# High and low halves of the mixer's operands in f16, scaled by 256, in place of f32r

## The chip, the cores and the metric

One Trainium2 chip, all 8 cores. Each core runs the same program on two of the sixteen sequences, and holds all of the weights; the cores do not talk to each other. The metric is the device time in microseconds (us) of the slowest core.

## What is computed

Two post-norm layers on x of shape (16, 1024, 256). The first is the mixer, a gated linear recurrence:

```python
u = x @ Wi.T + bi
g = sigmoid(x @ Wg.T + bg)
h[t] = g[t] * h[t-1] + (1 - g[t]) * u[t]
x = layernorm(x + h @ Wo.T + bo)
```

The second routes each token to some of 8 experts by the cosine of token and expert vectors. q, k and v are sums of the projections of the chosen experts, causal attention with one head of 128 follows, and the output is the sum of the chosen experts' output projections with the routing weights:

```python
q, k, v = (einsum('tc,ecd,te->td', x, w, m) for w in (q_proj, k_proj, v_proj))
x = layernorm(x + einsum('td,edc,te->tc', attention(q, k, v), o_proj, m * routing))
```

All of it is wanted nearly at f32 accuracy, so each matmul is done with operands split into a high and a low half, in three passes: high by high, low by high, high by low.

## The kernel before

The work of a core is cut into chunks of tokens. The 2 x 1024 tokens are four units of 512; unit 0 is two chunks of 256 tokens (chunks 0 and 1), and units 1 to 3 are chunks 2, 3 and 4. For each chunk c the mixer has these steps (m and k count the two halves of 128 channels):

- `x_split c k`: ScalarE rounds the transposed input to the high half `xh` (L893), and VectorE (L1097), or for chunks 1 and 2 GpSimd (L1413), makes the low half `xl` as the difference.
- `gate c m` and `inp c m`: TensorE, `project`, six matmuls each (2 k x 3 passes), with 256 moving columns for chunks 0 and 1 and 512 for the others. The weights `wr` are the stationary operand (high and low made once by `w_prep`: ScalarE L861, VectorE L1045).
- `tanh c m` on ScalarE (L902, L909, L911), `scan_in` (L1105, L1107) and `scan` (L1124) on VectorE make the hidden state `hbuf`. `h_split` writes its halves into the same `xh` (ScalarE L918) and `xl` (VectorE L1134).
- `x1_sum c g`: TensorE, one matmul that adds the output bias from `bo_rows` (L714) and 12 matmuls with 256 moving columns, where `xh` and `xl` are stationary. Chunks 0 and 1 have one such step, chunks 2 to 4 have two.
- `x1_add` (VectorE L1143, L1146), `ln` (VectorE L1157, GpSimd L1420 and L1422) and `ln_apply` (VectorE L1164) finish the first layer.

Then the router (`logits`, `route_mask`, `mask_turn`, which sends the mask through a DRAM tensor, and `mask_load`) gives masks. `mask c e` (VectorE L1285) multiplies the tokens with the mask of expert e, and `qkv g e o` (TensorE, L664, names `xm,wqkv`) adds up the projections. Attention (`score`, `exp`, `p_turn`, `pv`) and `o_proj` follow. All of these already have f16 halves.

Each engine walks one hand-written list of steps, `STEPS`, and issues its part of each step in that order; semaphores tie the engines together. The mixer's steps stand between those of the second layer. For example `qkv 0 6 0 | inp 3 1` and, later, `qkv 0 7 2 | ... | qkv 1 0 1`. TensorE meets `gate` and `inp` of chunk 3 between 36 and 53 us, `x1_sum 3` from 73 to 78 us, `gate` and `inp` of chunk 4 from 108 to 123 us and `x1_sum 4` from 129 to 133 us. After that the mixer is over.

A helper `passes` issues every three-pass matmul, so all of them have line L664, and the names of the operands tell them apart: `xh,wr` and `xl,wr` with `wr` stationary are `gate` and `inp`; `wr,xh` and `wr,xl` are `x1_sum`.

Of the kernel before, what the change touches and what calls it, by code (L numbers as in the profile page):

```python
# [380 lines left out]
def rglru_moe(nc, x, xt, wig, small, bo, gates, sim, q_proj, k_proj, v_proj, o_proj, out):  # L381
# [3 lines left out]
    with ExitStack() as ctx:  # L385
# [15 lines left out]
        wr = sb("wr", [P, 2, 3, KC, C], f32r)  # L401
# [76 lines left out]
        bo_pair, downs = bo_rows[0:2, 0:C], bo_rows[0:2, C:C + P]  # L478
# [30 lines left out]
        def free_signal(*step):  # L509
            return sem(FREED[step][0])  # L510
# [150 lines left out]
        def _(pe):  # L661
# [46 lines left out]
            def x1_sum(c, g):  # L708
                u, at, _ = chunk(c)
                bank_ready(pe, ("x1_sum", c, g))  # L710
                if (c, g) == (0, 0):
                    pe.wait_ge(sem("cleared"), 11)
                    pe.wait_ge(sem("bo_split"), 2)
                pe.matmul(bank_of("x1_sum", c, g), lhsT=downs, rhs=bo_pair.unsqueeze(1).to_broadcast([2, 2, C]), start=True, stop=False)  # L714
                wait(pe, "hl_ready", KC * (c + 1))
                if c == 0:
                    pe.wait_ge(sem("out_w_split"), 1)
                for t in range(2):
                    tok = slice(at.start + (2 * g + t) * P, at.start + (2 * g + t + 1) * P)
# [138 lines left out]
        def _(act):  # L858
            def w_prep(n):
                act.wait_ge(sem(f"w_loaded{n}"), 16)  # L860
                act.activation(wr[:, 0, n, :, :].rearrange("p k c -> p (k c)"), w_raw[:, n, :, :].rearrange("p k c -> p (k c)"),  # L861
                               ACT.Copy).then_inc(sem("w_high"), 1)

            def biases():

                act.wait_ge(sem("bias_loaded"), 16)
                act.activation(bias_gh[:, :], bias_ig[:, 1, :], ACT.Copy, scale=0.5).then_inc(sem("bias_halved"), 1)

# [26 lines left out]
            def tanh(c, m):  # L895
                u, tok, _ = chunk(c)
                if c == 0:
                    act.wait_ge(sem("bias_halved"), 1)

                wait(act, "scanned", KC * (c - 1) + m + 1 if u else 0)  # L900
                bank_full(act, "gate", c, m)
                act.activation(gbuf[:, m, tok], bank_of("gate", c, m)[:, 0:tok.stop - tok.start], ACT.Tanh, bias=bias_gh[:, m:m + 1],  # L902
                               scale=0.5).then_inc(free_signal("gate", c, m), 1)
                bank_read(act, "gate", c, m)

                if u >= 2:
                    wait(act, "scanned", KC * c + m)
                    wait(act, "vbuf_free", VBUF_USES[c, m])
                act.activation(vb(c, m)[:, tok], gbuf[:, m, tok], ACT.Identity, bias=roots[:, 0:1], scale=-0.5).then_inc(sem("inv_gate"), 1)  # L909
                if c >= ACT_GATES:  # L910
                    act.activation(gbuf[:, m, tok], gbuf[:, m, tok], ACT.Identity, bias=roots[:, 0:1], scale=0.5).then_inc(sem("gates_by_scalar"), 1)  # L911
# [124 lines left out]
        def _(dve):  # L1036
# [5 lines left out]
            def w_prep(n):  # L1042
                dve.wait_ge(sem("w_high"), (2, 1, 3)[n])
                high, low = (wr[:, s, n, :, :].rearrange("p k c -> p (k c)") for s in range(2))
                dve.tensor_tensor(low, w_raw[:, n, :, :].rearrange("p k c -> p (k c)"), high.bitcast(f32), ALU.subtract).then_inc(  # L1045
                    sem("out_w_split" if n == OUT_W else "w_split"), 1)
# [45 lines left out]
            def x_split(c, k):  # L1092
# [4 lines left out]
                dve.tensor_tensor(xl[:, u % 2, k, tok], x_raw(u)[:, k, tok], xh[:, u % 2, k, tok].bitcast(f32),  # L1097
                                  ALU.subtract).then_inc(sem(xl_made(c)[0]), 1)

            def scan_in(c, m):  # L1100
# [6 lines left out]
                dve.scalar_tensor_tensor(vb(c, m)[:, tok], bank_of("inp", c, m)[:, 0:tok.stop - tok.start], bias_ig[:, 0, m:m + 1],  # L1107
# [20 lines left out]
            def h_split(c, m):  # L1128
# [5 lines left out]
                dve.tensor_tensor(xl[:, u % 2, m, tok], hbuf[:, m, tok], xh[:, u % 2, m, tok].bitcast(f32),  # L1134
                                  ALU.subtract).then_inc(sem("hl_ready"), 1)

            def x1_add(c, g):
# [5 lines left out]
                dve.tensor_tensor(two, bank_of("x1_sum", c, g), two, ALU.add).then_inc(free_signal("x1_sum", c, g), 1)  # L1143
# [237 lines left out]
        def _(pool):  # L1381
# [25 lines left out]
            def x_split(c, k):  # L1407
# [5 lines left out]
                pool.tensor_tensor(xl[:, u % 2, k, tok], x_raw(u)[:, k, tok], xh[:, u % 2, k, tok].bitcast(f32),  # L1413
# [68 lines left out]
```

## Time and profile before

| | us |
|---|---|
| median of 3 runs (261.22 to 291.74) | 261.96 |
| the profiled execution, its own time | 262.85 |
| its span on the slowest core (core 4) | 261.1 |
| spans of the other cores | 257.5 to 260.0 |

| engine | busy us of core 4 | share |
|---|---|---|
| PE (TensorE matmuls) | 247.6 | 95% |
| PEld (TensorE weight loads) | 159.1 | 61% |
| DVE (VectorE) | 206.3 | 79% |
| ACT (ScalarE) | 113.4 | 43% |
| POOL (GpSimd) | 69.6 | 27% |

A matmul is pipelined: its duration in the profile is longer than the distance to the next one's start. So the pace of a run of matmuls is read as the difference of two starts divided by their count. A busy share near 100% of VectorE, on the other hand, means that it truly has no room.

### The profile page before, as it was taken

How to read it: one execution, taken by the hardware profiler on the slowest of the kernel's cores; microseconds unless marked ns; L12 is line 12 of the kernel's file. 1: busy time of each engine (PE TensorE's matmuls, PEld its weight loads, DVE VectorE, ACT ScalarE, POOL GpSimd, SP SyncE). 2: the span in 40 equal slices, each digit the busy share in tenths (PEclk: the TensorE clock that was granted, in tenths of full speed). 3: DMA queues.
4: the chain of work that ended last, by engine and by line, in shares of the span. 5: the costliest groups of instructions: out<-in, count | busy, mean ns of one | idle time of the engine just before them, and what ended most of it. 6: DMA issues, size and time to landing. Idle time of an engine off the chain costs nothing.

```text
span 261.1 us, 4747 instructions; the slowest of 8 cores (257.5 to 261.1 us)
## 1 busy us (share of the span) xinstructions
PE 247.6 (95%) x1657; PEld 159.1 (61%) x1657; DVE 206.3 (79%) x478; ACT 113.4 (43%) x247; POOL 69.6 (27%) x111
## 2 busy tenths in 40 slices
PE   8999899999999999999999999899999999999880
PEld 2686668889885445655464544445677677667530
DVE  3689999999899995468978997399985654966784
ACT  2765834425013420073334524044434648457842
POOL 5245120330002200031020412033445124416565
PEclk9999999999999999999999999999999999999996
DMA  4987980063050156050042754200233200445202
GB/s 109 225 234 169 236 277 3 3 148 88 11 161 3 30 115 159 1 120 0 4 90 61 104 97 86 110 4 11 60 35 78 83 0 0 123 90 95 80 0 80
DMA packets 45149, 22.11 MB, mean 85 GB/s; under 512 B 29252, under 2 KB 42822, under 8 KB 45126
## 3 DMA queue, kind: packets, MB, share of 16 engines
q1 hardware_dynamic: 45126, 21.81, 35.3%
q8 instruction: 13, 0.21, 0.3%
q14 instruction: 10, 0.08, 0.1%
HBM read 12.86 MB, written 2.13 MB: 57 GB/s over the span
## 4 chain that ended last, share of the span: by engine, by line
PE 66%; DVE 12%; DMA 7%; issue 6%; ACT 3%; POOL 3%; SPq 1%; POOLq 0%; DVEq 0%; ACTq 0%
PE banks L664 65%; DMA p<-w_mixer 3%; DMA mk<-mask_rows 2%; POOL side L1440 2%; DMA v<-vs 2%; DVE xm L1285 1%; DVE x L1350 1%; PE banks L714 1%; DMA mask_rows<-maskt 1%; DVE wqkv L1090 1%; DVE x L1358 1%; POOL rs L1450 1%; DVE st L1146 1%; DVE ps L1309 1%; ACT x L1025 1%
## 5 line engine op out<-in xcount | busy, mean ns | idle before, releaser
L664 PE MATMUL banks<-xm,wqkv 128*128 128x256 f16 (+1 forms) x864 | 134.3, 309 | 0.7 <-DVE xm L1285 0.7
L664 PEld LDWEIGHTS banks<-xm,wqkv 128*128 128x128 f16 x864 | 83.3, 98 | 45.4 <-issue 2.9
L1440 POOL TENSOR_TENSOR side<-side,tmp 128x256 f32<-128x256 f32 x48 | 38.2, 796 | 105.7 <-ACT tmp L1017 102.9
L664 PE MATMUL banks<-wo_e,a 128*128 128x512 f16 x192 | 47.7, 379 | 0.0
L1285 DVE TENSOR_TENSOR xm<-x1t,mk 128x2048 f16<-128x2048 f16 (+1 forms) x40 | 40.0, 1012 | 3.8 <-DMA mk<-mask_rows 3.8
L1350 DVE SCALAR_TENSOR_TENSOR x<-banks,cw,x 128x256 f32<-128x256 f32 x64 | 30.8, 481 | 6.5 <-PE banks L664 4.6
L1017 ACT ACTIVATE tmp<-banks,cw 128x256 f32<-128x256 f32 x48 | 20.6, 468 | 19.7 <-issue 17.0
L664 PEld LDWEIGHTS banks<-wo_e,a 128*128 128x128 f16 x192 | 18.1, 98 | 16.4 <-issue 0.6
L664 PE MATMUL banks<-xh,wr 128*128 128x512 f32 (+1 forms) x80 | 22.7, 370 | 0.6 <-POOL xl L1413 0.6
L967 ACT ACTIVATE p<-banks,negmax 128x128 f32<-128x128 f32 (+7 forms) x16 | 11.8, 738 | 22.4 <-DVE negmax L1302 21.2
L1420 POOL TENSOR_TENSOR vp<-mv,epsilons 128x4 f32<-128x4 f32 (+1 forms) x5 | 1.4, 278 | 70.0 <-DVE mv L1157 70.0
L1302 DVE TENSOR_REDUCE negmax<-banks 128x1 f32<-128x128 f32 (+7 forms) x16 | 12.0, 752 | 6.3 <-PE banks L800 6.3
L664 PEld LDWEIGHTS banks<-xh,wr 128*128 128x128 f32 x80 | 13.3, 188 | 3.9 <-POOL xl L1413 1.0
L1017 ACT ACTIVATE side<-banks,cw 128x256 f32<-128x256 f32 x16 | 7.5, 468 | 18.6 <-PE banks L664 11.8
L1309 DVE TENSOR_TENSOR ps<-p,ps 128x512 f16<-128x512 f32 (+3 forms) x22 | 12.3, 561 | 3.6 <-ACT ps L979 3.6
L664 PE MATMUL banks<-qk 128*128 128x512 f16 (+3 forms) x72 | 14.1, 326 | 0.4 <-DVE x L1350 0.4
L664 PE MATMUL banks<-xl,wr 128*128 128x512 f32 (+1 forms) x40 | 14.0, 350 | 0.0
L664 PE MATMUL banks<-pt,v 128*128 128x128 f16 (+3 forms) x126 | 13.0, 257 | 0.8 <-DMA v<-vs 0.8
L664 PE MATMUL banks<-wr,xh 128*128 128x256 f32 x64 | 12.5, 293 | 0.0
L664 PEld LDWEIGHTS banks<-pt,v 128*128 128x128 f16 x126 | 9.2, 98 | 5.3 <-DMA v<-vs 1.3
L979 ACT ACTIVATE ps<-p 128x512 f16<-128x512 f32 (+3 forms) x22 | 11.0, 508 | 0.5
L918 ACT ACTIVATE xh<-hbuf 128x512 fp32r<-128x512 f32 (+1 forms) x10 | 5.4, 544 | 13.1 <-DVE hbuf L1124 7.9
(151 smaller groups left out, 305.2 us busy)
## 6 DMA issues: line engine op xcount, KB each, us to landing
mk<-mask_rows SPq DMA_DIRECT2D x12, 256.0 KB, 5.1
x<-x SPq DMA_DIRECT2D x3, 512.0 KB, 8.6
y<-x SPq DMA_DIRECT2D x3, 512.0 KB, 2.9
xm<-q_proj SPq DMA_DIRECT2D x2, 512.0 KB, 10.9
xm<-k_proj SPq DMA_DIRECT2D x2, 512.0 KB, 12.5
pt<-v_proj SPq DMA_DIRECT2D x2, 512.0 KB, 9.1
x_late<-xt SPq DMA_DIRECT2D x4, 256.0 KB, 6.6
pt<-o_proj SPq DMA_DIRECT2D x1, 1024.0 KB, 15.1
```

Source lines behind the costliest of these rows:

```text
L664: r = pe.matmul(dst, lhsT=w, rhs=m, start=first and n == 0, stop=last and n == len(pairs) - 1)
L714: pe.matmul(bank_of("x1_sum", c, g), lhsT=downs, rhs=bo_pair.unsqueeze(1).to_broadcast([2, 2, C]), start=True, stop=False)
L918: act.activation(xh[:, u % 2, m, tok], hbuf[:, m, tok], ACT.Copy).then_inc(sem("hh_ready"), 1)
L967: act.activation(p32[:, j % 2, 0:w], bank_of("score", b, j)[:, 0:w], ACT.Exp, bias=negmax[:, g:g + 1], accum_out=psums[:, g:g + 1]).then_i ...
L979: act.activation(ps[:, j % 2, keys, 0, :], p32[:, j % 2, cols].rearrange("p (n k) -> p n k", n=n), ACT.Copy).then_inc(sem("ph_made"), 1)
L1017: act.activation(dst, bank_of("o_proj", b, j, part)[:, i * C:(i + 1) * C], ACT.Copy, scale=cw[:, j, 2 * part + i:2 * part + i + 1]).then_i ...
L1025: act.activation(x1[:, g, :], x1[:, g, :], ACT.Identity, bias=centre[:, g:g + 1], scale=1.0).then_inc(sem("y_centred"), 1)
L1285: dve.tensor_tensor(xm[:, e, :, tok], x1t[:, u % X1T_RING, :, tok], mk[:, e // 2, e % 2, tok].unsqueeze(1).to_broadcast([P, 2 * KC, tok.st ...
L1302: dve.reduce_max(negmax[:, g:g + 1], bank_of("score", b, j)[:, 0:w], AX.X, negate=True).then_inc(sem("max_found"), 1)
L1309: dve.tensor_tensor(ps[:, j % 2, keys, 1, :], p32[:, j % 2, cols].rearrange("p (n k) -> p n k", n=n), ps[:, j % 2, keys, 0, :], ALU.subtra ...
L1350: dve.scalar_tensor_tensor(x1[:, NT * b + j, :], bank_of("o_proj", b, j, part)[:, i * C:(i + 1) * C], cw[:, j, 2 * part + i:2 * part + i + ...
L1440: pool.tensor_tensor(side[:, j % 2, :], side[:, j % 2, :], tmp[:, n % TMP_RING, :], ALU.add).then_inc(sem("side_added"), 1)
```

## The change

The operands of the mixer's matmuls (`wr`, `xh`, `xl`) become f16 tensors. The number, order and shapes of the matmuls stay. The weights are multiplied by 256 (`UP`) before they are split, x and the hidden state are not, so the sums in PSUM are 256 times as large. The factor is taken back (`DOWN`) in the operations that read PSUM: in the scale of the tanh; for `inp` in the factor of the inverted gate with which it is multiplied, for which the bias of `inp` is scaled up by one more ScalarE operation of 128x2; and for `x1_sum` in a `scalar_tensor_tensor` in place of the `tensor_tensor` of `x1_add`. The row `downs` (1/256) that multiplied the output bias becomes a row of ones. GpSimd has one more memset ahead of everything. No step is moved.

```diff
-        wr = sb("wr", [P, 2, 3, KC, C], f32r)
+        wr = sb("wr", [P, 2, 3, KC, C], f16)
-        xh = sb("xh", [P, 2, KC, HT], f32r)
-        xl = sb("xl", [P, 2, KC, HT], f32r)
+        xh = sb("xh", [P, 2, KC, HT], f16)
+        xl = sb("xl", [P, 2, KC, HT], f16)
...
# ScalarE
             def w_prep(n):
-                               ACT.Copy).then_inc(sem("w_high"), 1)
+                               ACT.Copy, scale=UP).then_inc(sem("w_high"), 1)
             def biases():
                 act.activation(bias_gh[:, :], bias_ig[:, 1, :], ACT.Copy, scale=0.5).then_inc(sem("bias_halved"), 1)
+                act.activation(bias_up[:, :], bias_ig[:, 0, :], ACT.Copy, scale=UP).then_inc(sem("bias_halved"), 1)
             def tanh(c, m):
                 if c == 0:
-                    act.wait_ge(sem("bias_halved"), 1)
+                    act.wait_ge(sem("bias_halved"), 2)
-                               scale=0.5).then_inc(free_signal("gate", c, m), 1)
+                               scale=0.5 * DOWN).then_inc(free_signal("gate", c, m), 1)
-                act.activation(vb(c, m)[:, tok], gbuf[:, m, tok], ACT.Identity, bias=roots[:, 0:1], scale=-0.5).then_inc(sem("inv_gate"), 1)
+                act.activation(vb(c, m)[:, tok], gbuf[:, m, tok], ACT.Identity, bias=half_down[:, 0:1], scale=-0.5 * DOWN).then_inc(sem("inv_gate"), 1)
...
# VectorE
             def w_prep(n):
-                dve.tensor_tensor(low, w_raw[:, n, :, :].rearrange("p k c -> p (k c)"), high.bitcast(f32), ALU.subtract).then_inc(
+                dve.scalar_tensor_tensor(low, w_raw[:, n, :, :].rearrange("p k c -> p (k c)"), UP, high, ALU.mult, ALU.subtract).then_inc(
             def x_split(c, k):
-                dve.tensor_tensor(xl[:, u % 2, k, tok], x_raw(u)[:, k, tok], xh[:, u % 2, k, tok].bitcast(f32),
+                dve.tensor_tensor(xl[:, u % 2, k, tok], x_raw(u)[:, k, tok], xh[:, u % 2, k, tok],
             def scan_in(c, m):
-                dve.scalar_tensor_tensor(vb(c, m)[:, tok], bank_of("inp", c, m)[:, 0:tok.stop - tok.start], bias_ig[:, 0, m:m + 1],
+                dve.scalar_tensor_tensor(vb(c, m)[:, tok], bank_of("inp", c, m)[:, 0:tok.stop - tok.start], bias_up[:, m:m + 1],
             def h_split(c, m):
-                dve.tensor_tensor(xl[:, u % 2, m, tok], hbuf[:, m, tok], xh[:, u % 2, m, tok].bitcast(f32),
+                dve.tensor_tensor(xl[:, u % 2, m, tok], hbuf[:, m, tok], xh[:, u % 2, m, tok],
             def x1_add(c, g):
-                dve.tensor_tensor(two, bank_of("x1_sum", c, g), two, ALU.add).then_inc(free_signal("x1_sum", c, g), 1)
+                dve.scalar_tensor_tensor(two, bank_of("x1_sum", c, g), DOWN, two, ALU.mult, ALU.add).then_inc(free_signal("x1_sum", c, g), 1)
...
# GpSimd
-            pool.memset(downs, DOWN).then_inc(sem("cleared"), 1)
+            pool.memset(half_down[:, :], 0.5 * DOWN).then_inc(sem("cleared"), 1)
+            pool.memset(units, 1.0).then_inc(sem("cleared"), 1)
             def x_split(c, k):
-                pool.tensor_tensor(xl[:, u % 2, k, tok], x_raw(u)[:, k, tok], xh[:, u % 2, k, tok].bitcast(f32),
+                pool.tensor_tensor(xl[:, u % 2, k, tok], x_raw(u)[:, k, tok], xh[:, u % 2, k, tok],
```

## Rows read from the trace of the kernel before

**Rows 1.** Page, chain that ended last: shares of the span by engine

```profile
PE 66%; DVE 12%; DMA 7%; issue 6%; ACT 3%; POOL 3%; SPq 1%; POOLq 0%; DVEq 0%; ACTq 0%
```

**Rows 2.** Groups with shapes apart, PEld: count, busy us, mean ns of one, idle before

```profile
L664 PEld LDWEIGHTS banks<-xm,wqkv 128*128 128x128 f16 x864 | 83.3, 98 | 45.4 <-issue 2.9 <-DVE xm L1285 0.9
...
L664 PEld LDWEIGHTS banks<-xh,wr 128*128 128x128 f32 x80 | 13.3, 188 | 3.9 <-POOL xl L1413 1.0 <-DVE wr L1045 0.5 <-DVE x1t L1175 0.4
```

**Rows 3.** Timeline of TensorE: start us, us, line, operation, count; chunk 3

```profile
51.23 0.73 PE L664 MATMUL banks<-xh,wr 128*128 128x512 f32 x2
...
52.74 11.96 PE L664 MATMUL banks<-xm,wqkv 128*128 128x256 f16 x108
64.54 0.75 PE L664 MATMUL banks<-sn,x1t 128*128 128x8 f16 x24
...
73.16 0.39 PE L714 MATMUL banks<-bo_rows 2*128 2x512 f16 x1
...
74.99 1.49 PE L664 MATMUL banks<-xm,wqkv 128*128 128x256 f16 x12
```

**Rows 4.** Timeline of TensorE, chunk 4 and an f16 stretch of 512 columns

```profile
91.13 9.23 PE L664 MATMUL banks<-xm,wqkv 128*128 128x512 f16 x42
100.19 0.75 PE L664 MATMUL banks<-sn,x1t 128*128 128x8 f16 x24
...
107.67 0.81 PE L664 MATMUL banks<-wo_e,a 128*128 128x512 f16 x3
...
111.77 1.46 PE L664 MATMUL banks<-xm,wqkv 128*128 128x512 f16 x6
...
114.48 2.12 PE L664 MATMUL banks<-wo_e,a 128*128 128x512 f16 x9
...
121.78 0.72 PE L664 MATMUL banks<-xh,wr 128*128 128x512 f32 x2
...
123.27 2.76 PE L664 MATMUL banks<-xm,wqkv 128*128 128x512 f16 x12
...
129.59 0.38 PE L714 MATMUL banks<-bo_rows 2*128 2x512 f16 x1
...
133.37 1.47 PE L664 MATMUL banks<-wo_e,a 128*128 128x512 f16 x6
```

**Rows 5.** Timeline of VectorE: two waits for TensorE, and two masks

```profile
17.34 0.69 DVE L1143 TENSOR_TENSOR x<-banks,x 128x512 f32<-128x512 f32 x1 [0.66 <-PE banks L664]
...
47.45 0.69 DVE L1143 TENSOR_TENSOR x<-banks,x 128x512 f32<-128x512 f32 x1 [0.30 <-PE banks L664]
...
57.18 1.28 DVE L1285 TENSOR_TENSOR xm<-x1t,mk 128x1024 f16<-128x1024 f16 x2
```

**Rows 6.** Groups with shapes apart, VectorE

```profile
L1172 DVE TENSOR_TENSOR xs<-x,xs 128x1024 f16<-128x1024 f32 x3 | 3.7, 1219 | 1.1 <-ACT xs L927 1.1
```

**Rows 7.** Timeline of GpSimd, head of the kernel

```profile
12.28 0.72 POOL L1413 TENSOR_TENSOR xl<-xm,xh 128x256 fp32r<-128x256 f32 x1 [0.47 <-ACT xh L893]
16.55 2.52 POOL L1413 TENSOR_TENSOR xl<-xm,xh 128x512 fp32r<-128x512 f32 x2 [3.55 <-ACT xh L893]
19.25 0.23 POOL L1420 TENSOR_TENSOR vp<-mv,epsilons 128x2 f32<-128x2 f32 x1 [0.17 <-DVE mv L1157]
```

**Rows 8.** Timeline of ScalarE, head of the kernel

```profile
9.29 0.19 ACT L867 ACTIVATE bias_gh<-bias_ig 128x2 f32<-128x2 f32 x1
9.39 0.40 ACT L875 ACTIVATE a<-p 2x256 f16<-2x256 f32 x1
```

**Rows 9.** Page, DMA issues: KB each, median us from issue to landing

```profile
x<-x SPq DMA_DIRECT2D x2, 256.0 KB, 9.9
```

**Rows 10.** Chain that ended last, in order of time: start us, us, what

```profile
147.13 1.22 DVE negmax L1302
...
158.39 2.00 DMA mask_rows<-maskt
...
166.55 1.24 DVE xm L1285
```

More of the change, by code:

```diff
@@ L410, in rglru_moe @@
         bias_gh = sb("bias_gh", [P, KC], f32)
+        bias_up = sb("bias_up", [P, KC], f32)
         bo_rows = sb("bo_rows", [P, C + P], f16)
         roots = sb("roots", [P, E + UT], f32)
+        half_down = sb("half_down", [P, 1], f32)
         epsilons = sb("epsilons", [P, UT], f32)
         channels = sb("channels", [P, UT], f32)
-        xh = sb("xh", [P, 2, KC, HT], f32r)
-        xl = sb("xl", [P, 2, KC, HT], f32r)
+        xh = sb("xh", [P, 2, KC, HT], f16)
+        xl = sb("xl", [P, 2, KC, HT], f16)
         x_late = sb("x_late", [P, KC, HT], f32)
@@ L477, in rglru_moe @@
         bo_row, bo_high = p32[0:2, 1, T - C:T], a[0:2, 0, 0:C]
-        bo_pair, downs = bo_rows[0:2, 0:C], bo_rows[0:2, C:C + P]
+        bo_pair, units = bo_rows[0:2, 0:C], bo_rows[0:2, C:C + P]
         w_raw = p32[:, :, :].rearrange("p a t -> p (a t)")[:, 0:3 * KC * C].rearrange("p (w k c) -> p w k c", w=3, k=KC)
@@ L711, in x1_sum @@
                 if (c, g) == (0, 0):
-                    pe.wait_ge(sem("cleared"), 11)
+                    pe.wait_ge(sem("cleared"), 12)
                     pe.wait_ge(sem("bo_split"), 2)
-                pe.matmul(bank_of("x1_sum", c, g), lhsT=downs, rhs=bo_pair.unsqueeze(1).to_broadcast([2, 2, C]), start=True, stop=False)
+                pe.matmul(bank_of("x1_sum", c, g), lhsT=units, rhs=bo_pair.unsqueeze(1).to_broadcast([2, 2, C]), start=True, stop=False)
                 wait(pe, "hl_ready", KC * (c + 1))
@@ L1390, in _ @@
             pool.memset(channels[:, :], float(C)).then_inc(sem("cleared"), 1)
-            pool.memset(downs, DOWN).then_inc(sem("cleared"), 1)
+            pool.memset(half_down[:, :], 0.5 * DOWN).then_inc(sem("cleared"), 1)
+            pool.memset(units, 1.0).then_inc(sem("cleared"), 1)
             pool.memset(minus[:, :], -1.0).then_inc(sem("cleared"), 1)
-            pool.wait_ge(sem("cleared"), 11)
+            pool.wait_ge(sem("cleared"), 12)
             pool.affine_select(out=ident[:, :], in_=ident[:, :], compare_op=ALU.not_equal, fill=1.0, base=0,
```

## The prediction

> **What bounds the kernel now.** I read the page first, then the chain of work that ended last. TensorE carries 66% of that chain and VectorE 12% [rows 1], so a faster matmul looks like a gain at once. But the chain names one engine at a time and hides how close the next one is. So I went through the timelines of TensorE and VectorE side by side, for three things: the pace of matmuls in either type, every place where one engine waits for the other, and how long before its use each mask is ready.
>
> Pace. A run of 108 f16 matmuls of 256 columns goes from 52.74 to 64.54 us, 0.1093 us each [rows 3]. A run of 42 with 512 columns goes from 91.13 to 100.19, 0.2157 each [rows 4]. The f32r stretches are slower than this: `inp 3 1`, six matmuls of 512 columns, goes from 51.23 to 52.74, 1.51 us against 6 x 0.2157 = 1.29 [rows 3]. `x1_sum 3 0`, one bias matmul of 512 columns and 12 of 256, goes from 73.16 to 74.99, 1.83 us against 0.2157 + 12 x 0.1093 = 1.53 [rows 3]. Under them lies the weight load, 188 ns in f32 and 98 in f16 [rows 2].
>
> Who waits. From about 17 to 47 us VectorE has work without a break: it waits for TensorE for 0.66 us at 17.34 and for 0.30 us at 47.45 [rows 5], and otherwise for hardly anything. There TensorE follows VectorE's masks, splits and freed banks. From 51 us on the reader is to see TensorE without gaps, and masks that are ready ahead of use: the first two masks of unit 1 run from 57.18 to 58.46 [rows 5], so the first is done near 57.8, and TensorE comes to it after nine steps of six matmuls, at 52.74 + 54 x 0.1093 = 58.64 [rows 3]. It has 0.8 us to spare. Later, at 147.13, the chain passes to VectorE (the maximum of the last score of the first sequence, then the router), to the mask's way through DRAM, and back to the mask at 166.55 [rows 10]. That piece starts from a TensorE result, so whatever TensorE has gained by then moves it as a whole.
>
> **The change part by part.**
>
> *Matmuls, 0 to 51 us.* They get shorter, but VectorE sets the time. A gain passes only where VectorE waits for TensorE. At 17.34 it waits 0.66 us, for `x1_sum 0 0` (about 0.3 us shorter, like its sister above) and for the rows of x. Those were issued as the first of two DMAs with a median landing of 9.9 us [rows 9]; issued near 6.7 us on the queue's timeline, that is about 17 us, so I let 0.1 us pass, with 0 and 0.3 as ends. At 47.45 the wait is 0.30, and TensorE's stretch behind VectorE before it (`gate 3 0`, two `x1_sum`, `gate 3 1`) shortens by about 1 us, so all 0.30 goes. Together 0.4 us.
>
> *Matmuls, 51 to 78 us.* `inp 3 1` gains 1.51 - 1.29 = 0.22, the two steps `x1_sum 3` gain 0.30 each. 0.82 us. VectorE moves with only part of this. The slack of the masks, 0.8 us at 58.6, is more than the 0.22 by which TensorE runs ahead there.
>
> *Matmuls, chunk 4.* From 107.67 to 111.77, 18 matmuls of 512 columns, 12 of them f32r: 4.10 us against 18 x 0.2157 = 3.88, gain 0.22. From 111.77 to 114.48, twelve, six of them f32r: 2.71 against 2.59, gain 0.12. From 121.78 to 123.27, six: 1.49 against 1.29, gain 0.20. `x1_sum 4`, from 129.59 to 133.37: 3.78 against 2 x 1.53 = 3.06, gain 0.72 [rows 4]. Together 1.26 us. VectorE has waits there, so it follows.
>
> *The type against the rules.* The rows say that an f32 weight load is twice as long and that f32r stretches run 8 to 20% behind [rows 2 to 4]. The Trainium skill ("TensorE: Matmul & The Clock Gate", section Weight-path perf modes) says that the array takes one element per cell per cycle whatever its width, and that a weight load scales with columns, not bytes; by that alone this change would gain nothing, 262 us. The same section also says that the fast weight load comes on with 128 weights and a type that is not FP32; 188 against 98 ns agrees with this second rule.
>
> *Low halves on VectorE.* The subtractions now write f16. The nearest row is the subtraction that makes `xs`: f32 less f16 into f16, 1219 ns for 1024 elements [rows 6]; `xl` in f32r goes at the same rate. `scalar_tensor_tensor` in `w_prep` and `x1_add` has neighbours at the same rate in this kernel (the low halves of `wqkv`, q and k). 0, with 0.05 us per operation of `x1_add` as the other end, of which only the first three stand in the stretch that VectorE sets: 0.15.
>
> *ScalarE.* One more tiny operation stands ahead of the first tanh. The operation of its kind has the next one start 0.10 us after it (9.29, 9.39) [rows 8]. The head's chain runs through ScalarE there: loss 0.10, at least 0 and at most its duration of 0.19 [rows 8]. The added memset lies behind the load of x that the head waits for; 0.
>
> *GpSimd.* It makes four low halves, 0.72 us for 256 columns and 2.52 for two of 512 [rows 7]. No row shows it with f16 operands of this kind. Bounds: a fifth shorter, which saves at most the 0.17 us that it then waits anyway [rows 7]; or twice as long, priced below. The nearest row is itself in f32, and I take no change.
>
> Sum: 0.4 + 0.82 + 1.26 - 0.10 = 2.4 us. From 133 us on nothing of the mixer is left, and the order of waits there does not change, so it is carried to the end. The profiled execution takes 262.85, 0.9 above the median; 262.85 - 2.4 = 260.45 in its terms, and 261.96 - 2.4 = 259.6 against the median.
>
> **The rivals.**
>
> *A, all of it arrives.* If VectorE were no bound before 51 us, every step would gain: eight `x1_sum` x 0.30 = 2.4, twelve `gate` and `inp` with 512 columns x 0.2 = 2.4, eight with 256 columns x about 0.15 = 1.2. 6.0 us, 256.0. For it: TensorE's 66% of the chain [rows 1]. Against it: VectorE works through that stretch.
>
> *B, VectorE holds longer.* If the slack of the masks is used up (the 0.8 us at 58.6), the 0.82 us are lost in part or whole as well, and chunk 4's 1.26 remain: 260.7.
>
> *C, the pace is no matter of the type,* as by the first rule above: no change, 262.0. Against it, that all f16 stretches have one pace and all f32r stretches another.
>
> *D, GpSimd is slower in f16 and sets the head.* Its place: the two splits of chunk 2 from 16.55 to 19.07. Right behind them, with 0.17 us of waiting, comes the variance that the first layer norm needs [rows 7], and VectorE's whole stretch up to 47 us hangs on that. At a factor f the loss is 2.52 (f - 1) - 0.17 plus 0.72 (f - 1) for the split at 12.28. At f = 1.8 this is 2.4 and cancels the gain; at f = 2, 3.1, so 262.7; over 2% slower only from f = 3.4.
>
> **How the numbers follow.** The forecast 0.6 (258.8 to 260.4), A 0.1, B 0.17, C 0.06, D 0.07. Predicted 259.6. The forecast and B with the scatter of a few tenths of a per cent give 257.9 to 261.5; C, D and most of A are outside. Two per cent, about what a measurement of this kernel can tell from no change, is 5.2 us: below 256.7 only A ends, and not all of it: 0.06 faster. Over 267.2 only the far end of D: 0.02. Within: 0.92.
>
> **What would show it.** Weight loads of the mixer at 98 ns; `inp 3 1` in 1.3 us and each `x1_sum` in 1.53. VectorE's wait at 47 us gone, and TensorE with new small waits for VectorE before 51 us: that shows the loss of the early gain. The first mask of unit 1 about 0.3 us earlier; the mask at 166.55 about 2.4 earlier, and the same shift at the end. `xl` on GpSimd at 0.72 and 1.28 us; anything much longer, with `x1_add` of chunk 0 late, is D. The forecast is wrong if TensorE is without waits before 51 us (A), or waits for a mask between 58 and 85 (B).

## The result and the profile after

| | before | after |
|---|---|---|
| median of 9 runs, us | 262.1 (261.22 to 291.74) | 259.69 (258.96 to 260.69) |
| ratio, 95% interval | | 0.9914 [0.9901, 0.9926] |
| the profiled execution, its own time | 262.85 | 259.75 |
| its span on the slowest core | 261.1 (core 4) | 258.0 (core 1) |

The 291.74 is one execution in a slower state of the chip; ratios and intervals here and below are of the other executions alone.

The changed kernel is 0.9% faster, 2.4 us by the medians. That is within the 2% for which I gave 0.92, and 0.1 us above the 259.6 that was predicted. A second measurement gave the same (below). The way to the number was less exact than the number: two terms of the sum were wrong by 0.4 us each, in opposite directions. That they cancelled is luck.

The page of the changed kernel: the span, the busy time of each engine, and the chain's shares [rows 1].

```profile
span 258.0 us, 4749 instructions; the slowest of 8 cores (255.4 to 258.0 us)
...
PE 242.2 (94%) x1657; PEld 148.5 (58%) x1657; DVE 205.4 (80%) x478; ACT 113.4 (44%) x248; POOL 71.1 (28%) x112
...
PE 65%; DVE 13%; DMA 7%; issue 6%; ACT 3%; POOL 3%; SPq 1%; POOLq 0%; DVEq 0%; ACTq 0%
```

TensorE's busy time fell by 5.4 us and its weight loads by 10.6, for a gain of 2.4 at the end. The chain's shares hardly moved. Neither busy time nor share tells what a faster engine is worth here.

The groups with shapes apart (line, engine, operation and tiles, count | busy us, mean ns of one | idle before): the loads of the gates' weights [rows 2], and the subtractions that make the low halves.

```profile
L666 PEld LDWEIGHTS banks<-xh,wr 128*128 128x128 f16 x80 | 7.1, 98 | 8.8 <-DVE wr L1048 2.2
...
L1137 DVE TENSOR_TENSOR xl<-hbuf,xh 128x512 f16<-128x512 f32 x6 | 4.0, 673 | 0.0
L1417 POOL TENSOR_TENSOR xl<-xm,xh 128x512 f16<-128x512 f32 x2 | 2.3, 1155 | 2.9 <-ACT xh L896 2.9
```

The load goes from 188 to 98 ns, the time of the f16 loads of `xm,wqkv` [rows 2]. GpSimd's subtraction of 512 columns takes 1155 ns, against 2.52 us for two before [rows 7].

TensorE's timeline (start us, us, line, operation, count) of the places of [rows 3] and [rows 4]:

```profile
50.98 0.60 PE L666 MATMUL banks<-xh,wr 128*128 128x512 f16 x2
...
52.28 0.93 PE L666 MATMUL banks<-xm,wqkv 128*128 128x256 f16 x7
...
72.69 0.39 PE L716 MATMUL banks<-bo_rows 2*128 2x512 f16 x1
73.00 0.39 PE L666 MATMUL banks<-wr,xh 128*128 128x256 f16 x2
...
74.32 1.47 PE L666 MATMUL banks<-xm,wqkv 128*128 128x256 f16 x12
...
106.77 0.81 PE L666 MATMUL banks<-wo_e,a 128*128 128x512 f16 x3
...
110.66 1.46 PE L666 MATMUL banks<-xm,wqkv 128*128 128x512 f16 x6
...
113.25 2.10 PE L666 MATMUL banks<-wo_e,a 128*128 128x512 f16 x9
...
119.94 0.59 PE L666 MATMUL banks<-xh,wr 128*128 128x512 f16 x2
...
121.24 2.11 PE L666 MATMUL banks<-xm,wqkv 128*128 128x512 f16 x9
...
127.55 0.39 PE L716 MATMUL banks<-bo_rows 2*128 2x512 f16 x1
...
130.92 0.81 PE L666 MATMUL banks<-wo_e,a 128*128 128x512 f16 x3
```

`inp 3 1` takes 52.28 - 50.98 = 1.30 us (forecast 1.29). The stretches of chunk 4 take 3.89 (3.88), 2.59 (2.59) and 1.30 (1.29). But `x1_sum 3 0` takes 74.32 - 72.69 = 1.63 where 1.53 was forecast, and the two `x1_sum 4` together 3.37 where 3.06 was. The reason is in the first two rows of `x1_sum 3 0`: behind the bias matmul the next one starts after 0.31 us, not after 0.2157.

VectorE's timeline at the two places where it waited for TensorE [rows 5]:

```profile
17.47 0.69 DVE L1146 SCALAR_TENSOR_TENSOR x<-banks,x 128x512 f32<-128x512 f32 x1 [0.58 <-PE banks L666]
...
47.22 0.68 DVE L1146 SCALAR_TENSOR_TENSOR x<-banks,x 128x512 f32<-128x512 f32 x1
```

The wait at 47 us is gone; the one at 17 us stands, nearly as long. TensorE's own waits for VectorE between 17 and 52 us grew from 1.8 to 2.3 us on these two cores, as the prediction had named for a sign. The new form of `x1_add` costs nothing, 0.69 us as before.

GpSimd in the head of the kernel [rows 7]:

```profile
13.11 0.73 POOL L1417 TENSOR_TENSOR xl<-xm,xh 128x256 f16<-128x256 f32 x1 [0.53 <-ACT xh L896]
16.77 2.27 POOL L1417 TENSOR_TENSOR xl<-xm,xh 128x512 f16<-128x512 f32 x2 [2.93 <-ACT xh L896]
19.38 0.23 POOL L1424 TENSOR_TENSOR vp<-mv,epsilons 128x2 f32<-128x2 f32 x1 [0.34 <-DVE mv L1160]
```

The two large splits are 0.25 us shorter, and the wait behind them grew from 0.17 to 0.34: the spare time went where the prediction had put it.

The profiled cores differ by up to 2.6 us: their first matmul starts at different times (7.4 to 9.6 us after the change), and the work behind `x1_sum 4` takes 123.3 to 125.3 us up to the last step, in either kernel. So where the shift arises is read from means: the start of a step's first instruction, averaged over the eight cores of each profiled execution. `changed_again` is the repetition, `scaled_f32r` the experiment that stands first below.

| step (engine) | before | after | changed_again | scaled_f32r |
|---|---|---|---|---|
| `x1_add 0 0` (VectorE) | 16.96 | 16.57 | 16.47 | 17.72 |
| `x1_add 2 1` (VectorE) | 47.07 | 46.37 | 46.31 | 47.98 |
| the step behind `inp 3 1` (TensorE) | 52.36 | 51.44 | 51.37 | 53.27 |
| the step behind `x1_sum 3` (TensorE) | 77.87 | 76.52 | 76.47 | 78.82 |
| the step behind `x1_sum 4` (TensorE) | 132.52 | 130.07 | 130.02 | 133.34 |
| the last step (VectorE) | 256.61 | 254.39 | 254.24 | 257.34 |

`scaled_f32r` began 0.4 us later than before in `gate 0 0`, and on one of its cores the x rows landed only at 18.79 us, so that `x1_add 0 0` was over 1 us late there; from that row on its distances are those of before (30.3, 5.3, 25.6, 54.5 and 124.0 us against 30.1, 5.3, 25.5, 54.7 and 124.1).

The shift from before to after, each row less the row above: 0.39 us by `x1_add 0 0`, then 0.31, 0.22, 0.43, 1.10, and 0.23 given back behind it.

The means hide one thing, which decides some of the readings below. Within the profile before and within the one after, all distances but the last are the same on each core to 0.03 us, wherever the granted clock of TensorE was whole (1.00). It was not whole everywhere:

| distance, us | before | after, clock whole | after, clock fell near 30 us |
|---|---|---|---|
| `x1_add 0 0` to `x1_add 2 1` | 30.12 | 29.75 | 29.94 |
| on to the step behind `inp 3 1` | 5.29 | 5.06 | 5.08 |
| on to the step behind `x1_sum 3` | 25.5 | 25.09 | 25.09 |
| on to the step behind `x1_sum 4` | 54.50 | 53.55 | 53.55 |

On two of the eight cores of the changed kernel (0 and 4) the granted clock is 0.50 (1.2 GHz) for 3.4 us from about 30 us on, soon after TensorE has waited 1.0 us for VectorE's `maskt`; that costs 0.19 us by 47 us. In `changed_again` three cores have it. Over all profiles with f16 halves (`pool_twice`, below, apart) it is 30 of 80 cores, and in the three with f32r halves, `before`, `scaled_f32r` and `pace`, none of 24 near that time. What makes it fall on one core and not on another stays open. On two cores of the kernel before (4 and 5) the clock was 0.81 for 3.5 us near 117 us, and the last distance there was 55.12 us.

### The profile page after: what moved, and what is told of

The parts are those of the page before. It is cut to its first block, busy times and chain, and to the rows that moved or that the text cites. A ratio compares the mean times of both kernels' runs of the same rounds, so it can differ in the third digit from the quotient of the medians.

```text
span 258.0 us, 4749 instructions; the slowest of 8 cores (255.4 to 258.0 us)
## 1 busy us (share of the span) xinstructions
PE 242.2 (94%) x1657; PEld 148.5 (58%) x1657; DVE 205.4 (80%) x478; ACT 113.4 (44%) x248; POOL 71.1 (28%) x112
## 4 chain that ended last, share of the span: by engine, by line
PE 65%; DVE 13%; DMA 7%; issue 6%; ACT 3%; POOL 3%; SPq 1%; POOLq 0%; DVEq 0%; ACTq 0%
PE banks L666 64%; DMA p<-w_mixer 2%; DMA mk<-mask_rows 2%; POOL side L1444 2%; DVE xm L1288 2%; DMA v<-vs 1%; DVE x L1353 1%; PE banks L716 1%; DMA mask_rows<-maskt 1%; DVE x L1361 1%; POOL rs L1454 1%; DVE wqkv L1093 1%; DVE st L1149 1%; DVE ps L1312 1%; ACT x L1028 1%
## 5 line engine op out<-in xcount | busy, mean ns | idle before, releaser
L666 PE MATMUL banks<-xh,wr 128*128 128x512 f16 (+1 forms) x80 | 19.8, 337 | 2.8 <-DVE wr L1048 1.7
L666 PE MATMUL banks<-xl,wr 128*128 128x512 f16 (+1 forms) x40 | 13.5, 336 | 0.0
L666 PEld LDWEIGHTS banks<-xh,wr 128*128 128x128 f16 x80 | 7.1, 98 | 8.8 <-DVE wr L1048 2.2
L666 PE MATMUL banks<-wr,xh 128*128 128x256 f16 x64 | 11.0, 274 | 0.0
L921 ACT ACTIVATE xh<-hbuf 128x512 f16<-128x512 f32 (+1 forms) x10 | 5.4, 543 | 12.0 <-DVE hbuf L1127 6.1
```

Of the source, the lines that this page charges most:

```text
L666: r = pe.matmul(dst, lhsT=w, rhs=m, start=first and n == 0, stop=last and n == len(pairs) - 1)
L921: act.activation(xh[:, u % 2, m, tok], hbuf[:, m, tok], ACT.Copy).then_inc(sem("hh_ready"), 1)
```

## The experiments

Two questions stood open. Does VectorE set the time before 51 us, so that a gain of TensorE is lost there (V, the prediction's view) or does everything arrive (A)? And what is it in f32r that costs: the type's own pace (T), its long weight load (L), or something around the matmuls?

**The factor without the type.** The changed kernel with `wr`, `xh` and `xl` back in f32r; the factor 256, the added operation and the new form of `x1_add` stay.

```diff
-        wr = sb("wr", [P, 2, 3, KC, C], f16)
+        wr = sb("wr", [P, 2, 3, KC, C], f32r)
-        xh = sb("xh", [P, 2, KC, HT], f16)
-        xl = sb("xl", [P, 2, KC, HT], f16)
+        xh = sb("xh", [P, 2, KC, HT], f32r)
+        xl = sb("xl", [P, 2, KC, HT], f32r)
...
```

> The changed kernel with wr, xh and xl back in f32r: the scaling, the added ScalarE operation, the scalar_tensor_tensor forms and the memset stay. One part of the change alone. If the gain comes from the type of the matmul operands, this is no faster than the kernel before: 262.1 to 262.3 us (0 to 0.2 us slower, for the added ScalarE operation). If the other edits carry some of the gain, it lies clearly below 262, toward 259.7.

Measured: 262.99 us (261.93 to 263.91) beside 262.70 for the kernel before on the same chip, ratio 1.0011 [0.9988, 1.0034]. So the gain is the type's, and rival C falls. Against the kernel before, the scaling brings no loss that this can tell.

**A third chunk's splits on GpSimd.** This takes two subtractions off VectorE.

```diff
-POOL_SPLITS = (1, 2)
+POOL_SPLITS = (1, 2, 3)
```

> The changed kernel with the low halves of chunk 3 made by GpSimd instead of VectorE: two subtractions of 0.68 us each leave VectorE's unbroken stretch before 51 us. Theory V (VectorE sets the time up to 51 us, and swallowed most of TensorE's early gain there): faster than the changed kernel by up to 1.2 us (258.5 to 259.4), TensorE's small waits near 49 to 51 us shrink. Theory A (TensorE alone is the bound): no gain, 259.7. A loss would say that GpSimd's longer operations hold up VectorE or are late for TensorE.

Measured: 260.89 us, ratio 0.9926 [0.9901, 0.995], no gain against the changed kernel. The timelines of VectorE and GpSimd in this kernel show why:

```profile
32.14 2.41 DVE L1167 TENSOR_SCALAR x<-x,mv,rs 128x256 f32<-128x256 f32 x2
```

```profile
32.01 2.39 POOL L1417 TENSOR_TENSOR xl<-x_late,xh 128x512 f16<-128x512 f32 x2
```

The `ln_apply` that takes 0.73 us in the changed kernel took 2.41, as long as GpSimd's two splits beside it (2.39). VectorE was held by the engine that should have relieved it. The Trainium skill ("SBUF — State Buffer", section Who interferes with whom) says that a `tensor_scalar` in a two-port mode and a GpSimd operation exclude each other for the whole instruction, and the row agrees in time; which mode this operation ran in, no row shows. In all, VectorE's stretch grew by about 0.5 us (1.7 for the wait, less 0.6 for each of the two subtractions), and from `x1_add 1 0` to `x1_add 2 1` it took 18.69 us on all cores, against 18.17 in the changed kernel. What was added to VectorE arrived whole, which speaks for V.

**The bias matmul over 128 rows.** The two rows of the bias become 128, of which 126 are zero. The sum is the same.

```diff
-                pe.matmul(bank_of("x1_sum", c, g), lhsT=units, rhs=bo_pair.unsqueeze(1).to_broadcast([2, 2, C]), start=True, stop=False)
+                pe.matmul(bank_of("x1_sum", c, g), lhsT=bo_rows[:, C:C + P], rhs=bo_rows[:, 0:C].unsqueeze(1).to_broadcast([P, 2, C]), start=True, stop=False)
...
+            pool.memset(bo_rows[:, :], 0.0).then_inc(sem("bo_cleared"), 1)
+            pool.wait_ge(sem("bo_cleared"), 1)
```

> The changed kernel with the bias matmul of each x1_sum over 128 rows, 126 of them zero, instead of 2 rows; the same sums. The bias matmul now takes 0.31 us from its start to the next, where 512 f16 columns pace at 0.216. Theory R: the change in the number of rows costs the 0.1 us; with 128 rows it falls to 0.22, and x1_sum from 1.63 to 1.53 us; eight of them, four to five on the path: 0.4 us faster, 259.3. Theory W: the wait that stands behind the bias matmul costs it; then nothing changes, 259.7.

Measured: 259.04 us (four executions), ratio 0.9864 [0.9815, 0.9912], an interval that reaches into that of the change; so it was measured again below. TensorE's timeline at `x1_sum 3 0`:

```profile
72.00 0.38 PE L716 MATMUL banks<-bo_rows 128*128 128x512 f16 x1
72.21 0.38 PE L666 MATMUL banks<-wr,xh 128*128 128x256 f16 x2
...
73.52 1.47 PE L666 MATMUL banks<-xm,wqkv 128*128 128x256 f16 x12
```

The step now takes 1.52 us, the 1.53 of the prediction, and the next matmul starts 0.21 us behind the bias matmul. The weight loads tell the rest. In the changed kernel:

```profile
72.68 0.09 PEld L716 LDWEIGHTS banks<-bo_rows 2*128 2x128 f16 x1 [0.21 <-issue]
...
73.00 0.11 PEld L666 LDWEIGHTS banks<-wr,xh 128*128 128x128 f16 x2 [0.23 <-issue]
```

and in this one:

```profile
71.89 0.10 PEld L716 LDWEIGHTS banks<-bo_rows 128*128 128x128 f16 x1
72.00 0.31 PEld L666 LDWEIGHTS banks<-wr,xh 128*128 128x128 f16 x2
```

A load that goes with a two-row operand, and the full load behind it, each begin only with their own matmul (72.68 for the matmul at 72.69, 73.00 for the one at 73.00); between full operands the load runs 0.1 us ahead of its matmul. That is 0.1 us ahead of the bias matmul and 0.1 behind it, 0.2 per `x1_sum`: the distance over the two `x1_sum 3` falls from 25.09 to 24.67 us, and that over the two of chunk 4 from 53.55 to 53.13.

**GpSimd's splits twice.** For chunk 2, GpSimd makes each low half two times, as if it were twice as slow (rival D).

```diff
+                if c == 2:
+                    pool.tensor_tensor(xl[:, u % 2, k, tok], x_raw(u)[:, k, tok], xh[:, u % 2, k, tok],
+                                       ALU.subtract).then_inc(sem("xl_first"), 1)
+                    pool.wait_ge(sem("xl_first"), k + 1)
```

> The changed kernel with GpSimd making the low halves of chunk 2 twice, as if it were half as fast there: 2.3 us more on GpSimd ahead of the first layer norm of chunk 0. Rival D's price: with about 0.3 us of slack behind them, 1.9 to 2.1 us slower than the changed kernel, 261.7. If the head were not hung on GpSimd: 259.7 to 260.

Measured: 264.03 us, ratio 1.0041 [1.0013, 1.0068], more than expected. Against the changed kernel, by the means over the cores, the first `ln_apply` is 2.35 us later, `x1_add 1 0` 3.7, and the last step 3.5. The place is the one that rival D named, `ln_apply` waits for `rs` (VectorE's timeline on the slowest core, 2):

```profile
21.59 0.73 DVE L1167 TENSOR_SCALAR x<-x,mv,rs 128x256 f32<-128x256 f32 x2 [0.82 <-POOL rs L1430]
```

The way from 2.35 to 3.7 is not GpSimd's. The same stretch on core 1 and on core 2: the busy time of each engine with the granted clock (the third number from the end), a pair of TensorE's matmuls, and the router's first step on VectorE.

```profile
21.50:28.00 6.50, 5.44 (x36) 2.54 (x37) 5.75 (x25) 4.01 (x9) 3.04 (x4) 1.00 0.88 228
23.06 0.59 PE L666 MATMUL banks<-xh,wr 128*128 128x512 f16 x2
27.02 0.17 DVE L1214 TENSOR_TENSOR rt<-banks,rnorm 128x16 f32<-128x16 f32 x1 [0.21 <-issue]
```

```profile
21.50:28.00 6.50, 5.85 (x16) 2.65 (x17) 4.84 (x19) 2.54 (x6) 2.74 (x4) 0.50 0.90 198
23.07 1.06 PE L666 MATMUL banks<-xh,wr 128*128 128x512 f16 x2
29.24 0.17 DVE L1214 TENSOR_TENSOR rt<-banks,rnorm 128x16 f32<-128x16 f32 x1 [2.74 <-PE banks L666]
```

Core 1 is the only one whose clock stayed whole; there `x1_add 1 0` comes 2.38 us later behind `x1_add 0 0` than in the changed kernel (13.96 against 11.58), and nothing is added up to `x1_sum 4`. On the other seven the clock fell to 0.50 between 21 and 24 us, during or soon after the 2.97 us for which TensorE stands waiting for this `ln_apply`, and the same distance is 15.1 to 16.5. So 2.3 us more on GpSimd cost 2.4 by themselves, 0.3 to 0.5 above the price expected, and the lower clock on seven cores cost 1.1 to 2.5 more.

**VectorE relieved.** Its two subtractions of chunk 3 are made on 2 of 512 columns; the rest of that low half is left out of the sum.

```diff
+                if c == 3:
+                    tok = slice(tok.start, tok.start + 2)
```

> The changed kernel with VectorE's two subtractions for chunk 3 on 2 columns instead of 512, so the rest of that low half is left out (stale): 2 x 0.6 us leave VectorE's stretch between 32 and 36 us, and nothing is given to another engine. Theory V (VectorE sets the time there, and TensorE has little room behind it): up to 1.2 us faster than the changed kernel, of which what TensorE's own length allows, 0.5 to 1.2; the gain is there by 51 us. Theory A (TensorE alone is the bound): no gain.

Measured: 259.4 us, ratio 0.9892 [0.9858, 0.9926]. That is not told apart from the change by the times. By the means `x1_add 2 1` starts 0.58 us earlier than in the changed kernel, 0.10 of it already at 17 us. But this mean is of two kinds of cores. The granted clock (the third number from the end) and `x1_add 2 1` on core 0, then on core 7:

```profile
30.50:33.50 3.00, 2.98 (x26) 2.33 (x24) 3.00 (x9) 2.28 (x4) 1.95 (x4) 1.00 0.82 249
45.28 0.67 DVE L1148 SCALAR_TENSOR_TENSOR x<-banks,x 128x512 f32<-128x512 f32 x1
```

```profile
30.50:33.50 3.00, 3.00 (x13) 1.65 (x11) 3.00 (x10) 2.79 (x5) 1.76 (x4) 0.51 0.99 282
47.05 0.69 DVE L1148 SCALAR_TENSOR_TENSOR x<-banks,x 128x512 f32<-128x512 f32 x1 [0.66 <-PE banks L666]
```

On the four cores whose clock stayed whole, `x1_add 2 1` comes 17.1 us behind `x1_add 1 0`, where it took 18.17 before the relief: 1.05 us of gain for 2 x 0.54 us of VectorE's work (684 ns to 145 for each subtraction). All of it arrives, and VectorE does not wait for TensorE at this step. That is V; with A, work taken off VectorE would have moved nothing. On the four others, where the clock fell near 30 us, the distance is 18.36, as on the cores of the changed kernel with the same fall: no gain at all. There TensorE is the later one, and VectorE waits for it again.

By the last step this run is 1.06 us ahead of the changed kernel in the means; half of that came behind `x1_sum 4`, where the edit doesn't act.

**Three more matmuls, early and late.** Three matmuls of 512 columns by zeros, into a bank that is being summed, in `gate 3 0` (37 us) or in `gate 4 0` (108 us). They add nothing to the sum and 3 x 0.216 = 0.65 us to TensorE.

```diff
+                    if (name, c, m, k) == ("gate", 3, 0, KC - 1):
+                        for _ in range(3):
+                            pe.matmul(bank_of(name, c, m), lhsT=wr[:, 0, which, k, m * P:(m + 1) * P], rhs=zeros16[:, :], start=False, stop=False)
```

> The changed kernel with three more matmuls of 512 f16 columns (they add zero) in gate 3 0, at 38 us: 0.65 us of TensorE work in the stretch that VectorE sets. In the trace of the changed kernel the sum that VectorE needs at 47 us is ready 0.3 us early. Theory V: 0.3 of the 0.65 vanish, 0.35 us slower. Theory A: the whole 0.65 us.

> The same three matmuls in gate 4 0, at 108 us, where TensorE runs without waits. Both theories: 0.65 us slower than the changed kernel from there on. It is the yardstick for the run with the three early ones.

Measured: early 260.13 us, ratio 0.9914 [0.9885, 0.9943]; late 260.34, ratio 0.9924 [0.99, 0.9948]. The times don't separate them, the milestones do. Late, the 0.65 us arrive whole: the distance up to the step behind `x1_sum 4` is 54.20 us against 53.55, on all eight cores. Early, on the seven cores with a whole clock, `x1_add 2 1` comes 0.32 us later behind `x1_add 1 0` (18.49 against 18.17): half of the 0.65 passes, the 0.35 that V gave, and the rest is taken up by the time by which TensorE was early. (On the eighth core the clock fell near 30 us, and the distance is 19.01.)

**The pace of both types.** The kernel before, with stretches of matmuls behind its last real one: 36 in f32r, 36 in f16, then 36 in turn, of 512, 256 and 128 columns. Nothing waits for them but the end.

```diff
+            for n in (512, 256, 128):
+                for _ in range(36):
+                    pe.matmul(banks[3][:, 0:n], lhsT=wr[:, 0, 0, 0, 0:P], rhs=xh[:, 1, 0, 0:n], start=True, stop=True)
+                for _ in range(36):
+                    pe.matmul(banks[3][:, 0:n], lhsT=wqkv[:, 0, 0, 0, 0, :], rhs=qk[:, 0, 0, 0:n], start=True, stop=True)
+                for _ in range(18):
...
```

> The kernel before with stretches of independent matmuls at the end of TensorE's program, outside of anything that waits: for 512, 256 and 128 moving columns, 36 in f32r, 36 in f16, and 18 pairs that alternate. Theory T (the type costs pace in itself): f32r 0.234, 0.119 us per matmul at 512 and 256 columns against 0.216 and 0.109 in f16, and the alternating pairs cost more than the mean of both, by about 0.1 us per change to f32r. Theory L (the f32 weight load of 188 ns is the bound): f32r cannot go under about 0.19 us at 256 columns when nothing else is mixed in, nor at 128. If the pace is the same for both types, the slower stretches came from where they stood.

TensorE's timeline (the granted clock of this core was 1.000):

```profile
252.50 8.76 PE L860 MATMUL banks<-xh,wr 128*128 128x512 f32 x36
261.10 7.94 PE L862 MATMUL banks<-qk,wqkv 128*128 128x512 f16 x36
268.69 0.58 PE L864 MATMUL banks<-xh,wr 128*128 128x512 f32 x1
...
276.98 4.65 PE L860 MATMUL banks<-xh,wr 128*128 128x256 f32 x36
281.47 4.10 PE L862 MATMUL banks<-qk,wqkv 128*128 128x256 f16 x36
285.33 0.36 PE L864 MATMUL banks<-xh,wr 128*128 128x256 f32 x1
...
289.73 4.21 PE L860 MATMUL banks<-xh,wr 128*128 128x128 f32 x36
293.79 2.19 PE L862 MATMUL banks<-qk,wqkv 128*128 128x128 f16 x36
295.78 0.31 PE L864 MATMUL banks<-xh,wr 128*128 128x128 f32 x1
```

One thing has to be left out of the paces. At 512 columns the first f32r matmul of a stretch starts only 0.03 us behind the last f16 one, and the next 0.42 us later. Together that is 0.45 us, the sum of both paces; but divided over whole stretches it makes f32r look slower and f16 faster than they are. So the table goes by the starts of the second and the last matmul of each stretch:

| columns | f32r, us each | f16, us each | a pair in turn |
|---|---|---|---|
| 512 | 7.94 / 34 = 0.234 | 7.34 / 34 = 0.216 | 8.29 / 18 = 0.461 |
| 256 | 4.07 / 34 = 0.120 | 3.71 / 34 = 0.109 | 4.40 / 18 = 0.244 |
| 128 | 3.80 / 34 = 0.112 | 1.90 / 34 = 0.056 | |

These are the paces that T gave. f32r is slower by 8% at 512, 10% at 256, and by a factor of two at 128 columns. A floor at the load's 188 ns, as L had it, isn't there; but from 256 to 128 columns f32r hardly gets faster, so at short matmuls something else than the columns bounds it. The pairs take 0.01 to 0.02 us more than the sum of both paces, so a change of type costs next to nothing here, where T had 0.1.

The pace alone is only half of what the change gained: six times 0.018 is 0.11 us, and `inp 3 1` gained 0.21. The other half is in the first rows of the step in the kernel before:

```profile
51.23 0.73 PE L664 MATMUL banks<-xh,wr 128*128 128x512 f32 x2
51.80 0.40 PE L664 MATMUL banks<-xl,wr 128*128 128x512 f32 x1
52.04 0.62 PE L664 MATMUL banks<-xh,wr 128*128 128x512 f32 x2
52.50 0.40 PE L664 MATMUL banks<-xl,wr 128*128 128x512 f32 x1
```

The first two f32r matmuls take 0.57 us, the next two 0.46. It is the same in `x1_sum`, where the first two take 0.34 and later ones 0.23. So each f32r stretch pays 0.1 us once at its start. Why it is so there and not in the stretches of this run, no run shows.

**The change again, and the wider bias matmul again**, on one chip.

> The changed kernel, on the same chip as the three below, as what they are compared with: 0.991 of the kernel before, as measured.

> The changed kernel with the bias matmul over 128 rows, again, on the same chip as the changed kernel. In the first run each x1_sum after 51 us gave 0.2 us, 0.8 in all, and the end was 1.0 us earlier: expected 0.8 to 1.0 us under the changed kernel, ratio to the kernel before 0.987 to 0.988. If it was chance: 0.991.

Measured: the change 259.79 us, ratio 0.9903 [0.9886, 0.992]; with the bias matmul over 128 rows 259.0, ratio 0.9874 [0.9851, 0.9897]. The two intervals still touch, so the steps have to tell. By the means, `bo128_again` is 0.11 us ahead of `changed_again` at 17 us, 0.16 behind `inp 3 1`, 0.59 behind `x1_sum 3`, 1.01 behind `x1_sum 4`, and 1.13 at the end: 0.2 for each of the four steps after 51 us, 0.1 for `x1_sum 0 0`, and hardly anything for the three others before.

**The wider bias matmul, and less for VectorE.** `bo128`, and the `ln_apply` of chunk 1 moves from VectorE to ScalarE (with two small operations of GpSimd for the shift) and behind `x_split 3 1`.

```diff
-qkv 0 0 0 | mask 0 2 | x_split 3 0 | ln_apply 1 | load_x 1 | load_qkv 0 0 | w_high 2 0 | scan_in 2 1 | mask 0 3 | x_split 3 1 |
+qkv 0 0 0 | mask 0 2 | x_split 3 0 | load_x 1 | load_qkv 0 0 | w_high 2 0 | scan_in 2 1 | mask 0 3 | x_split 3 1 | ln_apply 1 |
...
+                    act.activation(x1[:, g, :], x1[:, g, :], ACT.Identity, bias=shift[:, 1, n:n + 1], scale=rs[:, g:g + 1]).then_inc(sem("x1_ready"), 1)
```

> The run above with the first layer norm's last step for chunk 1 (two operations, 0.7 us of VectorE's stretch at 33 us) moved to ScalarE, which idles there, behind the split of chunk 3. Theory V: TensorE then waits less for VectorE by 51 us, 0.3 to 0.5 us more gain than the bias matmul alone; ratio 0.985 to 0.987. Theory A: no more than the run above. If ScalarE is late with it, TensorE's transposes of chunk 1 wait at 35 us, and it is slower than the run above.

Measured: 258.85 us, ratio 0.9866 [0.9848, 0.9885]; its interval overlaps that of `bo128_again`. In the means it is 0.32 us ahead of `bo128_again` at 17 us, where the edit can't act, 0.64 ahead behind `inp 3 1`, and 0.66 at the end. So 0.3 us came from the 0.7 us taken off VectorE in the mean. Again it is two kinds of cores: on the three with a whole clock 0.65 us arrive between `x1_add 1 0` and `x1_add 2 1` (17.5 against 18.18; one of them had lost 0.3 ahead of that), on the five where the clock fell near 30 us 0.2 to 0.3. V holds once more, in a form that could be kept.

**Without the added operation of ScalarE.** `scan_in` takes the unscaled bias, so the output lacks nearly all of the bias of `inp`.

```diff
-                act.activation(bias_up[:, :], bias_ig[:, 0, :], ACT.Copy, scale=UP).then_inc(sem("bias_halved"), 1)
...
```

> The changed kernel without the added ScalarE operation of 128x2; scan_in takes the unscaled bias, so that the bias of inp is 256 times too small. The prediction's term: 0.10 us on the head's chain, so 0.1 us faster than the changed kernel, too little for the times but to be seen as an earlier first tanh after the weights. If VectorE's or GpSimd's waits cover it: 0.

Measured: 259.98 us, ratio 0.9922 [0.9904, 0.994], no faster than the change. The operation does cost where it stands: ScalarE's timeline in the changed kernel [rows 8],

```profile
9.52 0.19 ACT L869 ACTIVATE bias_gh<-bias_ig 128x2 f32<-128x2 f32 x1
9.61 0.19 ACT L870 ACTIVATE bias_up<-bias_ig 128x2 f32<-128x2 f32 x1
9.70 0.40 ACT L878 ACTIVATE a<-p 2x256 f16<-2x256 f32 x1
```

0.09 us from its start to the next one's. At the end nothing is seen of it, since the start of the whole chain scatters by more: the means of `gate 0 0` lie between 7.9 and 8.4 us over all runs.

## Why the prediction was right, and which of its steps were not

**VectorE sets the time before 51 us: held.** Work taken off it moved `x1_add 2 1` by as much where TensorE's clock was whole (`vec_relief`, and most of it in `bo128_lnact`), work added to it did the same (`pool3`), extra TensorE work there passed only in half (`early3`), and the wait at 47 us went as forecast: 0.31 us gained from 17 to 47 us in the mean, where I had 0.30. Rival A falls. That the mean fits so well is again luck: it is 0.37 on the cores with a whole clock and 0.18 on the two where the clock fell. The prediction had no term for the clock, and VectorE sets the time there with little room: on cores where the clock fell TensorE was the later one.

**The slack of the masks: held.** `inp 3 1` gained 0.21 and brought 0.22, and the next distance shrank by the 0.2 of each of its two `x1_sum`. Rival B falls.

**The head: wrong, 0.1 less 0.1 against 0.39 (0.49 in the repetition).** The step that failed is "so I let 0.1 us pass, with 0 and 0.3 as ends". I took the landing of the x rows for the later bound, and I looked at `x1_sum 0 0` alone. Neither was right. The 9.9 us are the median of two DMAs; the rows that `x1_add 0 0` needs landed at 16.43 us on the core shown before and at 13.4 to 16.4 on all eight, while it starts 0.04 us behind the end of TensorE's last matmul on each of them. VectorE still waits for TensorE there, 0.58 us, and TensorE's stretch begins with GpSimd's last split of chunk 1, which releases 15 matmuls of chunk 1's gates ahead of `x1_sum 0 0`. From the start of that split to `x1_add 0 0` it was 17.34 - 12.28 = 5.06 us on the core shown before [rows 5, 7] and 17.47 - 13.11 = 4.36 in the profile after. In the means it is 4.98 before and 4.36 in both profiles of the change; in `scaled_f32r` it is 4.92 on the seven cores where the x rows came in time. So about 0.6 us pass. Ahead of that split the change's profiles are 0.1 to 0.2 us later than before: the added operation's 0.09, and the scatter of the weights' arrival.

**Each `x1_sum`: mis-sized, 0.30 against 0.20.** The working took the 0.2157 us of a full matmul for the bias matmul. It takes 0.31 in either type. The gain is the 12 others, 74.99 - 73.47 = 1.52 us in the timeline before, 74.32 - 73.00 = 1.32 after. The gain is the pace and, once per step, the dearer start of an f32r stretch. Four such steps after 51 us make 0.4 too much; `bo128` shows that the missing 0.1 is behind the bias matmul, and finds another 0.1 ahead of it.

**Chunk 4: 1.26 forecast, 1.10 seen.** The three stretches of `gate` and `inp` gave 0.21, 0.12 and 0.19, as worked out; `x1_sum 4` gave 0.41 for 0.72. That adds up to 0.93, and on the cores with a whole clock in both kernels 0.95 came (54.50 to 53.55 us). The rest of the 1.10 is no gain of the change: two of the eight cores before had the clock of 0.81 near 117 us and took 55.12. Behind 133 us 0.1 to 0.2 is lost again in the means, within the scatter of 123.3 to 125.3 us that this stretch has in either kernel. The mask at 166.55 us, for which I had named 2.4, comes 2.1 us earlier in the mean, and 2.3 in the repetition.

**The small terms.** VectorE at nothing: held (0.69 us for `x1_add`, 673 ns for a subtraction of 512 columns). ScalarE at 0.10: held (0.09). GpSimd without change: it was 10% faster (2.27 against 2.52 us for two [rows 7]) and this brought nothing, as its bound said. Rival D's place was right and its price 0.3 to 0.5 us too low, where the clock stayed whole; the lower clock that followed on seven of eight cores is in none of its terms.

**The two rules.** The f16 paces of [rows 3] and [rows 4] hold in the changed kernel. Of the two rules in the Trainium skill ("TensorE: Matmul & The Clock Gate", section Weight-path perf modes), the faster load for types other than FP32 agrees: 98 against 188 ns. The one by which an element's width makes no difference does not carry over from f16 to f32r: 0.234 against 0.216 us at 512 columns, 0.112 against 0.056 at 128. How much of this is the load's and how much the matmul's no run separates, since every f32r matmul had an f32r load of its own.

The best version that was run is the change with the bias matmul over 128 rows: 0.9864 and 0.9874 of the time before, against 0.9914 and 0.9903 for the change alone. The intervals touch; the 0.2 us of each `x1_sum` behind 51 us are seen on every core of `bo128_again`. `bo128_lnact` (0.9866) is not told apart from it.

## What to carry to other kernels

A faster matmul is worth what passes the places where another engine waits for TensorE: find these, and for each follow TensorE's stretch back to what released it, since all matmuls from there on count and not only the step that is waited for. Read the pace of a step from its own first and last start, piece by piece: an odd matmul in it (few rows, or the first of its type) keeps its price when the rest gets faster. Look at the granted clock of each core before a mean is explained: here one edit brought 1.05 us on four cores and nothing on the four others. Work moved to GpSimd to relieve VectorE can hold VectorE for just as long.

## What the runs showed that I had not expected

- A matmul with a stationary operand of 2 rows costs 0.1 us ahead and 0.1 behind over one with 128 rows, and the weight loads at both its ends are then not drawn ahead: 0.31 against 0.21 us to the next start.
- f32r at 128 columns takes 0.112 us, twice f16's 0.056, and at 512 only 8% more. In the kernel each stretch of f32r also paid 0.1 us once at its start.
- With the shorter matmuls the granted clock fell to 0.50 for 3.4 us near 30 us on 30 of 80 profiled cores, and on none of 24 with f32r. It cost 0.19 us in the changed kernel and took away the whole gain of `vec_relief` on its cores; with the bias matmul over 128 rows it cost nothing.
- Two `tensor_scalar` of VectorE took 2.41 us instead of 0.73 beside two GpSimd subtractions.
- GpSimd's subtraction with an f16 high half and result takes 10% less than with f32r at 512 columns (1155 against 1282 ns in the group).
